# Sums of squares for a cross-attention RMS norm, laid out by token quarters and turned by VectorE

**Trace summary.** The page is one execution under the profiler, slowest core; times in us unless marked ns, Lnnn a source line. Parts: engine busy times, 40 slices in busy tenths (PEclk is TensorE's granted clock), DMA queues, the critical chain, the costliest instruction groups (busy, mean ns, idle before and its releaser), DMA issues.

```text
span 748.0 us, 13319 instructions
## 1 busy us (share of the span) xinstructions
PE 719.6 (96%) x4760; PEld 524.8 (70%) x4760; DVE 485.3 (65%) x837; ACT 440.6 (59%) x828; POOL 346.4 (46%) x339
## 2 busy tenths in 40 slices
PE   6999999999999999999999999999999999999995
PEld 4978875555555686767777777777777777666873
DVE  4877777777777573557566556466565664758736
ACT  4871117777778675556565466464754564765626
POOL 0812113343103451774755765747557656474602
PEclk9999999999999999999999999999999999999998
DMA  8515981082921023120110110201101002000002
GB/s 329 203 31 95 169 154 42 2 134 38 167 94 67 18 68 114 33 82 15 57 42 28 48 50 28 70 14 43 55 28 42 28 7 81 27 1 0 1 1 112
DMA packets 23624, 48.97 MB, mean 65 GB/s; under 512 B 4682, under 2 KB 5450, under 8 KB 22986
## 3 DMA queue, kind: packets, MB, share of 16 engines
q1 hardware_dynamic: 23582, 48.40, 25.7%
HBM read 33.02 MB, written 2.10 MB: 47 GB/s over the span
## 4 chain that ended last, share of the span: by engine, by line
PE 81%; DVE 9%; ACT 3%; POOL 3%; issue 2%; DMA 1%; SPq 0%; POOLq 0%; DVEq 0%; ACTq 0%
PE ps L1640 33%; PE ps L1974 10%; PE ps L1644 9%; PE ps L1963 6%; PE ps L1921 4%; PE ps L1828 4%; PE ps L1779 4%; PE ps L1808 3%; PE ps L1915 2%; PE ps L1785 2%; PE ps L1814 2%; PE ps L2135 1%; POOL small L531 1%; PE ps L1661 1%; DVE small L1125 1%
## 5 line engine op out<-in xcount | busy, mean ns | idle before, releaser
L1640 PE MATMUL ps<-x1T,wqs 128*128 128x512 f32 x768 | 190.1, 396 | 1.4 <-DVE x1T L1320 1.4
L1640 PEld LDWEIGHTS ps<-x1T,wqs 128*128 128x128 f32 x768 | 140.5, 188 | 30.3 <-DVE x1T L1320 1.7
L892 ACT ACTIVATE sq<-ps 128x512 f32<-128x512 f32 x64 | 38.2, 597 | 97.3 <-PE ps L1640 97.1
L1266 DVE TENSOR_REDUCE small<-ps 128x4 f32<-128x1024 f32 x64 | 78.3, 1224 | 13.4 <-PE ps L1785 12.7
L761 ACT ACTIVATE pt<-ps 128x512 f32<-128x512 f32 x128 | 69.5, 595 | 24.3 <-PE ps L1814 23.5
L1640 PE MATMUL ps<-ws,xs 128*128 128x512 f32 x276 | 65.3, 393 | 0.8 <-DVE ws L1165 0.8
L531 POOL TENSOR_TENSOR small<-small,mhalf 128x8 f32<-128x8 f32 x32 | 52.5, 1641 | 15.3 <-DVE small L1364 15.3
L1640 PEld LDWEIGHTS ps<-ws,xs 128*128 128x128 f32 x276 | 51.1, 188 | 11.5 <-DVE ws L1165 1.3
L537 POOL TENSOR_TENSOR prob<-prob,maskx 128x512 f32<-128x512 f32 x32 | 41.4, 1293 | 32.2 <-DVE prob L1370 32.2
L422 POOL TENSOR_TENSOR wqs<-wqraw,wqs 128x512 fp32r<-128x512 f32 x32 | 41.9, 1316 | 28.1 <-DVE wqs L1121 28.1
L547 POOL TENSOR_TENSOR prob<-prob,small 128x512 f32<-128x512 f32 x32 | 34.7, 1085 | 43.4 <-DVE small L1383 43.3
(11 more groups left out here) (186 smaller groups left out, 1451.9 us busy)
## 6 DMA issues: line engine op xcount, KB each, us to landing
stk<-cpt SPq DMA_DIRECT2D x96, 128.0 KB, 5.4
wqraw<-in_wqT SPq DMA_DIRECT2D x32, 256.0 KB, 2.6
wxraw<-in_woT SPq DMA_DIRECT2D x32, 256.0 KB, 2.6
wraw<-in_wqkv SPq DMA_DIRECT2D x3, 1024.0 KB, 13.3
kvraw<-in_wvT SPq DMA_DIRECT2D x2, 1024.0 KB, 11.3
xraw<-in_xT SPq DMA_DIRECT2D x8, 256.0 KB, 5.9
xres<-in_x SPq DMA_DIRECT2D x8, 256.0 KB, 2.7
out_y<-fout SPq DMA_DIRECT2D x8, 256.0 KB, 2.0
```

The lines of the kernel that those rows point to most:

```text
L892: nc.scalar.activation(sq[:, j % 2, sl], ps[:, nh, :], ACT.Square)
L1266: nc.vector.tensor_reduce(heads(top_of(i, c), 2), ps[:, 2 * c:2 * c + 2, :].rearrange("p r (j k) -> p r j k", j=2), AX.X, ALU.max).then_in ...
L1640: last = mm(dst, left(a, k), right(b, k), start=at_ == 0, stop=at_ == len(n) - 1)
```

**Old kernel.**

| what | before |
|---|---|
| median of three runs | 751.32 us (751.26 to 767.01) |
| the profiled execution: its own time / span | 749.96 / 748.0 us |
| PE busy | 719.6 us, 96% |
| DVE busy | 485.3 us, 65% |
| ACT busy | 440.6 us, 59% |
| POOL busy | 346.4 us, 46% |
| granted TensorE clock | 0.997 |
| chain that ended last | PE 81%, DVE 9%, ACT 3%, POOL 3% |

**Reference program.**

```python
def rmsnorm(x, w, eps=EPS):
    var = jnp.mean(xf * xf, axis=-1, keepdims=True)
    return w * (xf * jax.lax.rsqrt(var + eps))
q = (x @ q_proj_w.T)            # 32 heads of 128
...
q = rmsnorm(q, q_norm_w)
k = rmsnorm(k, k_norm_w)
scores = einsum('bhqd,bhkd->bhqk', q, k) * scale + mask
attn = softmax(scores)
out = einsum('bhqk,bhkd->bhqd', attn, v)
return out @ o_proj_w.T
```

**Modification.** The ones-products run over token quarters: product q takes, from each of the eight blocks of 128 tokens, the 32 tokens of quarter q, and writes 256 columns to row block q. DVE's transpose, which turns each block of 32 x 32 in place, then puts the sum of token 32q + r of block n at partition 32q + r, column 32n. The ACT copy and the two PE transposes go. In the loop, DVE's sixth output sum is moved ahead of a row sum.

```diff
@@ ACT: the helper, and its call for every head
-            def norm_row(g, j):
-                act.wait_ge(n_mm, XR * g + j + 1)
-                copy(nrow[:], ps[:, 3, 0:SEQ]).then_inc(n_row, 1)
...
@@ DVE
             def mean_square(g, j):
+                dve.wait_ge(n_mm, XR * g + j + 1)
+                nc.vector.transpose(nrow[:], ps[:, 3, 0:SEQ]).then_inc(n_tr, 1)
                 dve.wait_ge(n_tr, XR * g + j + 1)
-                sums = ps[:, 3, SEQ:].rearrange("p (c b e) -> p b c e", c=2, b=B)[:, :, :, 0]
-                nc.vector.tensor_scalar(small[:, 72:80].rearrange("p (b c) -> p b c", b=B), sums, 1.0 / XD, EPS,
-                                        ALU.mult, ALU.add).then_inc(n_sb, 1)
+                sums = nrow[:].rearrange("p (n e) -> p n e", e=32)[:, :, 0]
+                nc.vector.tensor_scalar(small[:, 72:80], sums, 1.0 / XD, EPS, ALU.mult, ALU.add).then_inc(n_sb, 1)
...
                 y_sum(g - 1, 2, 0)
-                row_sum(g, 2)
                 mean_square(g, 3)
                 y_sum(g - 1, 2, 1)
+                row_sum(g, 2)
                 scores_out(g, 3)
...
@@ PE: norms_scores, then turn_scores
-                for b in range(B):
-                    last = mm(ps[32 * b:32 * (b + 1), 3, 0:SEQ], ones[:], sq[:, j % 2, b * SEQ:(b + 1) * SEQ],
+                squares = sq[:, j % 2].rearrange("p (n t) -> p n t", t=P)
+                for q in range(4):
+                    own = slice(32 * q, 32 * (q + 1))
+                    last = mm(ps[own, 3, 0:SEQ].rearrange("p (n t) -> p n t", t=32), ones[:], squares[:, :, own],
                               start=True, stop=True)
...
-                pe.wait_ge(n_row, h + 1)
-                for c in range(2):
-                    last = turn(ps[:, 3, SEQ + c * P:SEQ + (c + 1) * P], nrow[:, c * P:(c + 1) * P])
-                last.then_inc(n_tr, 1)
                 pe.wait_ge(st_sb, h + 1)
```

More of the change, by code:

```diff
@@ L180, in decoder_layer @@
         wq_hi, wq_lo, wx_hi, wx_lo = map(sem, ("wq_hi", "wq_lo", "wx_hi", "wx_lo"))
-        q_mm, q_free, n_mm, n_row, n_tr, sx_mm = map(sem, ("q_mm", "q_free", "n_mm", "n_row", "n_tr", "sx_mm"))
+        q_mm, q_free, n_mm, n_tr, sx_mm = map(sem, ("q_mm", "q_free", "n_mm", "n_tr", "sx_mm"))
         st_sb, st_tr, key_sb = sem("st_sb"), sem("st_tr"), sem("key_sb")
@@ L939, in first_group @@
                 q_parts(0, 1, 0)
-                norm_row(0, 0)
                 scores_copy(0, 0)
@@ L946, in first_group @@
                 exp_of(0, 0)
-                norm_row(0, 1)
                 scores_copy(0, 1)
@@ L954, in first_group @@
                 exp_of(0, 1)
-                norm_row(0, 2)
                 scores_copy(0, 2)
                 q_parts(0, 3, 1)
-                norm_row(0, 3)
                 scores_copy(0, 3)
@@ L970, in group @@
                 q_parts(g, 1, 0)
-                norm_row(g, 0)
                 scores_copy(g, 0)
@@ L981, in group @@
                 q_parts(g, 2, 0)
-                norm_row(g, 1)
                 scores_copy(g, 1)
@@ L988, in group @@
                 q_parts(g, 3, 0)
-                norm_row(g, 2)
                 scores_copy(g, 2)
@@ L995, in group @@
                 q_parts(g, 3, 1)
-                norm_row(g, 3)
                 scores_copy(g, 3)
```

**After the run.** Change in run time: -0.5%.

The changed kernel took 751.11 us (median of 22 runs, 747.71 to 878.36) against 754.62 us for the kernel before in the same series (22 runs, 751.12 to 767.01). The ratio is 0.995, with a 95% interval of 0.9928 to 0.9972: faster by 0.5%, or 2 to 5 us. The forecast of 743.5 us stood for 0.990 of 751.32 us, about 8 us.

What follows compares the result with a forecast made beforehand. TensorE was taken to bound the head-group loop: 7.4 us from 32 transpose pairs plus 1 us in the last group, less 0.5 us for shallower pipelining, brings 751.3 us to 743.4, say 743.5 us; range 740.5 to 747.5 us.

Steps and rivals of the forecast that it cites:

- What leaves PE there leaves the time; what DVE gains has 20 us of room: Loop over head groups: PE, busy 50.19 of 50.3 us, sets the time; 32 removed transpose pairs save 7.4 us.
- The block transpose: DVE's added work, a transpose of 128x256 per head: estimated at 0.4 us each, 13 us in all.
- the reordered row sum: DVE's row sum in the loop, moved by the change: slack of more than a microsecond, so given nothing.
- 1 us back in the last group: Last head group, PE idle 2.3 of 52.3 us: with sums ready earlier, POOL's power runs under PE's work, 1 us gained.
- A pair of transposes: Two PE transposes removed from each of 32 heads: 0.23 us a pair on the chain, perhaps a little less in the loop.
- The first group: First head group: an earlier start, but two block transposes enter a chain through DVE and POOL; counted as zero.
- The rival in which the ones-products slow down: Ones-products reading squares in 32-column pieces double from 0.57 us, adding 18.2 us: about 761.6 us; no separate chance given.

**Why the prediction was right in direction and wrong in size.**

The forecast was about 8 us, from 751.3 to 743.5 us; measured were 0.5%, 2 to 5 us, of which the two traces place 2.2 us. Of the 5.7 us in between, some 3.6 us are a wait of PE in the loop, and some 1.6 us are missing in the last group.

**The main cause.** Taking two PE transposes from each head shortened PE's work by some 0.8 us in an iteration of four heads, but the iteration only from 50.27 to 50.08 us, because PE then waits once in each for the last output sum of DVE. The sum stands in DVE's list behind the fourth head's scaled scores, these behind POOL's power, and that behind a division which needs a row sum that the change made some 0.7 us later. With only the last two output sums put ahead of the scaled scores, PE's wait was gone and the iteration took 49.48 us; the same move in the kernel before left it at 50.27 us. So 0.6 of 0.8 us in each of six iterations, some 3.6 us, went with this wait; among runs of like granted clock (0.99) the kernel with the two sums put ahead took 747.4 to 748.9 us and the changed one 750.2 to 752.4 us.

**The step that failed: "What leaves PE there leaves the time; what DVE gains has 20 us of room".** The forecast took the whole time that PE saves in the loop as gained, since DVE is idle for 20 us of an iteration. That is idle time summed over the iteration. What counts is the room at one place: in the kernel before, the last output sums ended 0.39 us ahead of PE. In the changed kernel PE comes there earlier, and the row sum on which these sums hang starts 0.76 us behind its exponentials instead of at once. The block transpose (0.43 us) ran while DVE would have waited for these exponentials; the scaling of the turned sums (0.19 us) and the sixth output sum (0.69 us), which now stand ahead of the row sum, ran in between.

**Also wrong, and the term put at nothing: the reordered row sum "has slack of more than a microsecond".** POOL takes its work in order, so a later row sum delays the division and then the next head's power. With the reorder alone in the kernel before, an iteration grew from 50.27 to 51.00 us, 4.4 us for six, and among runs of like clock the kernel took some 4 us more. Yet putting the row sum back in the changed kernel was no cure: the output products then waited 0.91 us for the sixth output sum, and an iteration took 50.6 us.

**Mis-sized: 1 us back in the last group.** There, pairs and earlier sums together gave 0.23 us in place of about 1.9 us. Counted from the group's start, the first head's power began 1.25 us earlier, as it no longer waited for PE's transposes; but the scaled scores came only 0.28 us earlier, since in DVE's list they stand behind a split of the values that waits for ACT. The third and fourth head's block transposes stand behind output sums, in a chain that ends at PE. Moving them ahead shortened the stretch by 0.40 us in one run, without a gain in the whole time; what holds the rest was not isolated.

**Right.** PE bound the loop of the kernel before: putting its last two output sums ahead of the scaled scores left the iteration at 50.27 us. A pair of transposes was worth about 0.2 us on PE (0.8 us for four; forecast 0.23 us each). The block transpose takes 0.44 us (estimate 0.4 us). The first group gained 0.76 us where its four pairs and nothing else, about 0.9 us, had been counted. The rival in which the ones-products slow down, since they read their squares in pieces of 32 columns, did not come: four products took 0.57 us before and after.

**What to carry to other kernels.**

When work moves from the bound engine to one with idle time, don't ask how much of an iteration that engine is idle, but how long before the bound engine needs it each of its results is ready; here DVE had 20 us of idle time and 0.39 us of room. In a list that is worked off in order, put what the bound engine waits for ahead of what waits for a third engine: here two output sums ahead of scores that waited for a power were worth 0.6 us in an iteration. And when the bound engine is relieved, look for the next result it will meet too early, by reading its waits after the change and not its busy share.

**What the runs showed of the hardware.**

A DVE instruction on only eight columns can be held by POOL. In the changed kernel the scaling reads the turned sums from SBUF and writes SBUF; mostly it takes 0.2 us, but beside a POOL subtraction on SBUF it lasted as long as that. The timelines of DVE and of POOL in the changed kernel, then both with the transpose left in PSUM:

```profile
509.70 1.28 DVE L1350 TENSOR_SCALAR small<-nrow 128x8 f32<-128x8 f32 x1
```

```profile
509.67 1.29 POOL L422 TENSOR_TENSOR wqs<-wqraw,wqs 128x512 fp32r<-128x512 f32 x1
```

```profile
509.19 1.29 POOL L422 TENSOR_TENSOR wqs<-wqraw,wqs 128x512 fp32r<-128x512 f32 x1
...
509.23 0.17 DVE L1350 TENSOR_SCALAR small<-ps 128x8 f32<-128x8 f32 x1
```

Read from PSUM, every scaling in the loop took 0.17 us, here beside the same subtraction of POOL. The Trainium skill says in "SBUF — State Buffer", section "SBUF: two separate sides", that DVE in a two-port mode and GpSimd take turns at one pair of ports for a whole instruction. This trace agrees: 1.28 us for 0.2 us of work, ending with POOL's 1.29 us; that the scaling ran in such a mode is inferred, no run shows it. A block transpose of 128x256 out of PSUM took 0.44 us on DVE, where the pair of PE transposes that it replaced cost PE 0.2 us and needed a copy of 0.39 us on ACT.
